# Packing the loaded register values of a graph-attention kernel in pairs, and giving ScalarE all compares of its steady part

### What is the reference?

```python
def conv(x, src, dst, qw, qb, kw, kb, vw, vb, sw, sb):      # two heads of 128
    q, k, v = (x @ qw + qb), (x @ kw + kb), (x @ vw + vb)   # each as (N, 2, 128)
    alpha = einsum('ehd,ehd->eh', q[dst], k[src]) / sqrt(128)
    ex = exp(alpha - segment_max(alpha, dst)[dst])
    w = ex / (segment_sum(ex, dst)[dst] + 1e-16)
    agg = segment_sum(w[:, :, None] * v[src], dst)
    return agg.mean(axis=1) + x @ sw + sb
h = conv(x, src, dst, layer 1) + x @ lin1_w + lin1_b
y = layernorm(x + conv(h, src, dst, layer 2) + h @ lin2_w + lin2_b)
```

### Which lines change?

Pairs of the ring places, and pairs of the node tiles for DVE, are stored in one 32-bit value (second number times a power of two, plus the first), and so are the node tile and the chunk count of a step for PE. The loads fetch half as many values, and shifts and masks of the registers take the numbers apart. Three more small vector instructions in the preparation make the packed rows. In the steady part no compare is DVE's any more; those after the last step_alpha stay.

```diff
@@ -42,7 +42,7 @@
 BC = 8
 GQ = 8
 S_SLOTS = 9
-DVE_EVERY = 6
+BIN_BASE, SLOT_BASE, COUNT_BASE = 32, 128, 32
 TAIL_SLOTS = 24
 NB = 3
 G = 4
@@ -64,6 +64,7 @@
 BLOCK_OF = tuple(j for j in range(NBLK) for _ in range(SIZES[j]))
 assert CHUNKS + BINS - 1 <= STEPS and STEPS % BC == 0 and STEPS % RB == 0
 SPAN = BINS - 1
+assert RING <= SLOT_BASE and BINS <= COUNT_BASE and BINS <= BIN_BASE and RB % 2 == 0
 assert RING > SPAN + max(SIZES) + S_SLOTS + 1 and CHUNKS < 4 * RING
 assert LATE_ROWS + 2 * (ROW_SETS - 1) < LATE_DST and LATE_MASKS + T_AHEAD + 2 <= MASK_TILE
 assert LATE_MASKS + 2 + BINS <= SIZES[0] + S_SLOTS
@@ -136,6 +137,7 @@
         wlin = tmp([2, F])
         bq_wide = tmp([P])
         qk_bias = tmp([2, CW])
+        bin_all = tmp([STEPS], i32)[0:1]
         tmp = lender(table_f[:, MASK_TILE:BINS, :].rearrange("p t c -> p (t c)"))
         dl_r = tmp([NBLK, P])[0:BLK]
         dl_rb = tmp([NBLK, P], bf16)[0:BLK]
@@ -173,9 +175,9 @@
         src_e = sb("src_e", [P, CT * P], i32)
         ring_f = sb("ring_f", [P, 3, CT])
         ndl_e = sb("ndl_e", [P, STEPS])
-        bin_i = sb("bin_i", [1, STEPS], i32)
-        tile_i = sb("tile_i", [1, STEPS, 2], i32)
-        slot_i = sb("slot_i", [1, STEPS], i32)
+        bin_i = sb("bin_i", [1, STEPS // 2], i32)
+        tile_i = sb("tile_i", [1, STEPS], i32)
+        slot_i = sb("slot_i", [1, STEPS // 2], i32)
         link = sb("link", [2, STEPS + 1])
         linkneg = sb("linkneg", [2, STEPS + 1])
         carry_f = sb("carry_f", [2, STEPS])
@@ -276,27 +278,30 @@
 
             return t[:, ::-1]
 
+        def pairs_of(etype, row, step, base, most):
+
+            _, v = nc.values_load_multi_w_load_instructions(
+                row[0:1, step // 2:(step + RB) // 2], engines=[etype], min_val=0, max_val=base * base - 1,
+                skip_runtime_bounds_check_because="two numbers below the base, by the staircase and the ring")
+            bits = base.bit_length() - 1
+            return [(v[k // 2] >> bits * (k % 2) & base - 1).with_bounds(min_val=0, max_val=most) for k in range(RB)]
+
         def bins_of(etype, step):
 
+            return pairs_of(etype, bin_i, step, BIN_BASE, BINS - 1)
+
+        def tiles_of(etype, step):
+
             _, v = nc.values_load_multi_w_load_instructions(
-                bin_i[0:1, step:step + RB], engines=[etype], min_val=0, max_val=BINS - 1,
-                skip_runtime_bounds_check_because="a step's bin is step - chunk, within 0..24 by the staircase")
-            return v
-
-        def tiles_of(etype, step):
-
-            _, v = nc.values_load_multi_w_load_instructions(
-                tile_i[0:1, step:step + RB, :].rearrange("o s v -> o (s v)"), engines=[etype], min_val=0, max_val=CHUNKS,
-                skip_runtime_bounds_check_because="a step's tile of nodes, within 0..24 by the staircase, and the number of "
-                                                  "chunks up to its own, 1..CHUNKS")
-            return [(v[2 * k].with_bounds(min_val=0, max_val=BINS - 1), (v[2 * k + 1] & 511).with_bounds(min_val=1, max_val=CHUNKS)) for k in range(RB)]
+                tile_i[0:1, step:step + RB], engines=[etype], min_val=0, max_val=COUNT_BASE * (CHUNKS + 1) - 1,
+                skip_runtime_bounds_check_because="a step's tile of nodes, 0..24 by the staircase, and the number of chunks "
+                                                  "up to its own, 1..CHUNKS, times COUNT_BASE")
+            return [((x & COUNT_BASE - 1).with_bounds(min_val=0, max_val=BINS - 1),
+                     (x >> COUNT_BASE.bit_length() - 1 & 511).with_bounds(min_val=1, max_val=CHUNKS)) for x in v]
 
         def slots_of(etype, step):
 
-            _, v = nc.values_load_multi_w_load_instructions(
-                slot_i[0:1, step:step + RB], engines=[etype], min_val=0, max_val=RING - 1,
-                skip_runtime_bounds_check_because="a chunk's slot is its number modulo RING")
-            return v
+            return pairs_of(etype, slot_i, step, SLOT_BASE, RING - 1)
 
         def slots():
 
@@ -320,7 +325,7 @@
         by_dve = [False] * STEPS
         for a, _, cs in slots():
             for c in cs:
-                by_dve[c] = a is None or c % DVE_EVERY == 1
+                by_dve[c] = a is None
 
         def made(l, c, dve):
 
@@ -902,10 +907,15 @@
             V.tensor_copy(wkT[:, :, F], bk[:, :, :].rearrange("p l h -> p (l h)")).then_inc(S["wk_bias"], 1)
             V.tensor_copy(bq_wide, bq[:, 0, 0:1].to_broadcast([P, P])).then_inc(S["bq_ready"], 1)
             dve.wait_ge(S["prep_mm"], 2)
-            V.tensor_tensor(bin_i[:, :], step_f[0:1], bank_r[64:65, 0:STEPS], ALU.subtract)
-            V.tensor_tensor(tile_i[:, :, 0], step_f[0:1], bank_r[64:65, 0:STEPS], ALU.subtract)
-            V.tensor_scalar(tile_i[:, :, 1], bank_r[64:65, 0:STEPS], float(CHUNKS - 1), 1.0, ALU.min, ALU.add)
-            V.tensor_copy(slot_i[:, :], bank_r[96:97, 0:STEPS])
+            V.tensor_tensor(bin_all, step_f[0:1], bank_r[64:65, 0:STEPS], ALU.subtract)
+            V.tensor_scalar(tile_i[:, :], bank_r[64:65, 0:STEPS], float(CHUNKS - 1), float(COUNT_BASE), ALU.min, ALU.mult)
+            step(V.tensor_copy(slot_i[:, :], bank_r[96:97, 0:STEPS:2]))
+            V.scalar_tensor_tensor(out=tile_i[:, :], in0=tile_i[:, :], scalar=float(COUNT_BASE), in1=bin_all,
+                                   op0=ALU.add, op1=ALU.add)
+            V.scalar_tensor_tensor(out=bin_i[:, :], in0=bin_all[:, 1:STEPS:2], scalar=float(BIN_BASE), in1=bin_all[:, 0:STEPS:2],
+                                   op0=ALU.mult, op1=ALU.add)
+            V.scalar_tensor_tensor(out=slot_i[:, :], in0=bank_r[96:97, 1:STEPS:2], scalar=float(SLOT_BASE),
+                                   in1=slot_i[:, :], op0=ALU.mult, op1=ALU.add)
             V.tensor_tensor(firsts, bank_r[0:2, 0:STEPS], step128[0:2], ALU.subtract)
             copied(1, V.tensor_tensor(lasts, bank_r[32:34, 0:STEPS], step128[0:2], ALU.subtract))
```

### Where does the old version spend its time?

The page is one execution under the profiler, slowest core; times in us unless marked ns, Lnnn a source line. Parts: engine busy times, 40 slices in busy tenths (PEclk is TensorE's granted clock), DMA queues, the critical chain, the costliest instruction groups (busy, mean ns, idle before and its releaser), DMA issues.

```text
span 1190.5 us, 33715 instructions
## 1 busy us (share of the span) xinstructions
PE 970.2 (81%) x6792; PEld 772.3 (65%) x6792; DVE 989.7 (83%) x5262; ACT 790.6 (66%) x2594; POOL 755.7 (63%) x804
## 2 busy tenths in 40 slices
PE   4868888798988878889986777888887878788886
PEld 2546667676767667678753555666676767676775
DVE  5798888898989889888577686878898888898976
ACT  1456667686868778777254564667686869688756
POOL 7777677777777777700057777777777777776000
PEclk9988899998989999999897989899999999899989
DMA  5333233333323333200123332333333233232001
GB/s 141 82 79 90 78 82 79 79 91 80 88 74 88 81 81 89 72 24 2 36 76 79 80 85 76 81 81 84 78 89 79 79 82 88 72 86 60 1 1 55
DMA packets 51950, 87.14 MB, mean 73 GB/s; under 512 B 16699, under 2 KB 25169, under 8 KB 51761
## 3 DMA queue, kind: packets, MB, share of 16 engines
q0 software_dynamic: 25024, 51.30, 17.5%
q10 hardware_dynamic: 17280, 27.82, 8.5%
q1 hardware_dynamic: 9457, 5.87, 1.7%
HBM read 81.58 MB, written 3.34 MB: 71 GB/s over the span
## 4 chain that ended last, share of the span: by engine, by line
PE 27%; DVE 20%; issue 19%; POOL 17%; DMA 9%; ACT 3%; DVEq 3%; ACTq 0%; SPq 0%; POOLq 0%
POOL gathered L436 17%; PE ps L729 13%; DVE junk L1005 9%; PE ps L717 8%; DVE acc L1036 7%; DMA gathered<-h_rows,src_e 6%; DMA gathered<-in_x,src_e 3%; ACT whot L548 2%; PE ps L828 2%; PE ps L823 1%; DVEq L1005 1%; PE ps L812 1%; DVE apart L1016 1%; DVEq L1036 1%; PE ps L704 1%
## 5 line engine op out<-in xcount | busy, mean ns | idle before, releaser
L729 PE MATMUL ps<-gathered,whot 128*128 x3328 | 558.2, 295 | 75.7 <-ACT whot L548 52.9
L548 ACT ACTIVATE whot<-apart,below 128x128 f32<-128x128 bf16 x1664 | 554.2, 388 | 96.4 <-DVE apart L1016 69.3
L729 PEld LDWEIGHTS ps<-gathered,whot 128*128 128x128 f32 x3328 | 452.7, 199 | 142.5 <-issue 111.6
L717 PE MATMUL ps<-table,hot_t 128*128 x2496 | 441.1, 287 | 92.1 <-SPq L379 38.8
L1005 DVE SCALAR_TENSOR_TENSOR junk<-ps,gathered 128x129 f32<-128x129 f32 x1664 | 414.5, 287 | 93.8 <-PE ps L717 52.8
L436 POOL DMA_INDIRECT gathered<-in_x,src_e x391 | 376.6, 963 | 125.6 <-issue 81.1
L436 POOL DMA_INDIRECT gathered<-h_rows,src_e x391 | 374.6, 958 | 119.0 <-issue 77.7
L1036 DVE TENSOR_TENSOR acc<-ps,acc 128x258 f32 x832 | 352.2, 423 | 39.2 <-PE ps L729 24.8
L717 PEld LDWEIGHTS ps<-table,hot_t 128*128 128x128 bf16 x2496 | 251.4, 101 | 173.1 <-issue 132.4
L532 ACT ACTIVATE apart<-col_b,ndl_e 128x128 bf16<-128x128 bf16 x618 | 239.2, 387 | 0.0
L1005 DVE DVE_READ_ACCUMULATOR junk<-ps,gathered 128x1 f32 x1664 | 137.0, 82 | 0.4
(11 more groups left out here) (178 smaller groups left out, 560.9 us busy)
## 6 DMA issues: line engine op xcount, KB each, us to landing
dl_bc<-local_dst_rows ACTq DMA_DIRECT2D x102, 256.0 KB
gathered<-in_x,src_e POOLq DMA_INDIRECT x391
gathered<-h_rows,src_e POOLq DMA_INDIRECT x391
h_rows<-table SPq DMA_DIRECT2D x6, 256.0 KB, 2.3
out<-x_rows SPq DMA_DIRECT2D x6, 256.0 KB
dl_bc<-local_dst_rows SPq DMA_DIRECT2D x2, 256.0 KB
table<-in_L_gnn_q_w ACTq DMA_DIRECT2D x2, 128.0 KB
table<-in_L_gnn_k_w ACTq DMA_DIRECT2D x2, 128.0 KB
```

The lines of the kernel that those rows point to most:

```text
L548: last = nc.scalar.activation(whot[:, c % UN, h, :], apart[:, c % UN, :], ACT.Exp, scale=FAR, bias=below[:, j % 2, h, o:o + 1])
L717: last = nc.tensor.matmul(bank_t[n % NB][:, 0:CW], hot_t[:, n // BC % 2, t % BC, :], table[:, bass.ds(b, 1), part, :].rearrange("p o c -> ...
L729: last = nc.tensor.matmul(bank_u[n % NB][:, h * C1:(h + 1) * C1], whot[:, c % UN, h, :], gathered[:, bass.ds(slot, 1), :].rearrange("p o c ...
```

### How long did it take before?

| what | value |
|---|---|
| time, median of 3 runs (range) | 1192.14 us (1189.16 to 1196.53) |
| profiled execution: time, span | 1192.31 us, 1190.5 us |
| busy, share of the span: PE, PEld | 970.2 us (81%), 772.3 us (65%) |
| busy: DVE, ACT, POOL | 989.7 us (83%), 790.6 us (66%), 755.7 us (63%) |
| 350 to 450 us, busy: PE, DVE, ACT | 83.74 us, 89.54 us, 77.00 us |
| chain that ended last, by engine | PE 27%, DVE 20%, issue 19%, POOL 17%, DMA 9% |
| mean granted clock of TensorE | 0.936 |

### Did it help?

Change in run time: +10.5%.

The change makes the kernel slower by a tenth: 1314.98 us (1312.84 to 1319.21, 9 runs) against 1190.32 us, a ratio of 1.1047 with a 95% interval from 1.1028 to 1.1067. The profiled execution has a span of 1313.0 us at a mean granted clock of 0.953, against 0.936 before, so TensorE's clock is not the reason.

The account below looks back on a forecast made before the run. VectorE was taken to bound the kernel, with TensorE right behind. Up to 52 us of relief (compares 32 us, loads about 20 us), counted at 40%, about 21 us, gave 1171 us, range 1147 to 1196 us.

Parts of the forecast that it names:

- the engine that sets the pace: Steady part: VectorE, busy for 88%, is what everything waits for longest; TensorE about 84%, ScalarE about 76%.
- the prediction counted 32 us: Steady part: 124 compares at 259 ns each leave VectorE, at most 32 us of its work.
- TensorE's wait for the weighted one-hots: Steady part: TensorE waited 26.0 us in 450 us behind ScalarE's 32.7 us of waits for VectorE's compares, which ScalarE loses.
- The halved loads were to relieve VectorE of 20 us: VectorE's register loads: two thirds of its 15.2 us "issue" waits in 450 us go, about 20 us over both layers.
- The halved loads were to save TensorE 0.77 us in eight steps: TensorE's register loads: half the values, at about 64 ns a value, save 0.77 us in eight steps.
- The rival of the prediction: TensorE and VectorE queues: unpacking at each use costs net 30 ns in 832 steps, near 1210 us; slower by over 1%: 0.13.

### Why was the prediction wrong?

**The main cause.** The register operations that unpack the values stand on TensorE's own instruction queue, and that queue sets the pace of much of the steady part. The change adds 2912 of them, 3.5 a step. With one needless mask a step added to the kernel before, and nothing else, the time rose from 1189.62 to 1233.01 us, and with two from 1191.86 to 1280.79 us, 52 and 53 ns of kernel time an operation. With TensorE's loads put back to the unpacked form in the changed kernel, 1314.98 us fell to 1201.84 us; with VectorE's put back instead it fell only to 1308.99 us.

**The sum.** In the changed kernel with VectorE's loads put back to the unpacked form, TensorE's packing cost 117 us (1191.86 to 1308.99 us). By the price of the masks, 2912 operations at 53 ns are 154 us. Against this stand shorter loads. With tile and count alone packed for TensorE the kernel before lost 48.9 us (1189.62 to 1238.5 us), 40 us less than with the two masks, which are as many register operations; its load is shorter by 53.6 us in all. The load of ring places is shorter by 27 us in all, and what that gave was not measured by itself: from nothing to all of it, the sum is 114 to 87 us, so 3 to 30 us of the 117 stay open.

The trace gives the same sum in time of the queue. On TensorE's queue the next instruction starts 92 to 97 ns after each register operation, so the 2912 operations take 280 us of the queue, and the shorter loads take 80 us off: 200 us, of which the 117 are 59%. For one mask a step the same ratio is 56% (43.4 of 77 us), for two 58% (88.9 of 154 us), and for tile and count alone 45% (48.9 of 108 us). These are estimates from the trace's starts and the times. So about half or a little more of the time added to this queue came out as kernel time; the rest, it seems, fell where TensorE waited for something else. Why one kernel has 45% and the others 56 to 59% is left open.

**Step by step.**

- The prediction took VectorE for the engine that sets the pace, because it was busy for 88% and TensorE for 84%. This is the step from which the others went wrong. Busy shares leave out register work. The profile before had the sign: in the 450 us from 100 us on, TensorE's weight loads stood still for "issue" for 52.6 us ahead of step_u (the matmuls that sum the edges by node) and 35.3 us ahead of step_t (those that spread the rows to the edges), against 15.2 us ahead of VectorE's multiply-and-sum. The prediction left these out. With the compares alone moved, VectorE was busy for 18.9 us less over the whole kernel (the prediction counted 32 us), and the kernel was no faster.
- With the compares on ScalarE, TensorE's wait for the weighted one-hots was to shrink. Their number was right (124 moved), and so was it that ScalarE had room for them; the gain was not: with the compares alone moved the kernel took 1189.09 us, a ratio of 0.9987 (0.9966 to 1.0008). ScalarE's wait for VectorE's compares fell from 32.7 to 2.0 us in the 450 us, TensorE's wait for ScalarE only from 26.0 to 25.1 us.
- The halved loads were to relieve VectorE of 20 us. The durations were right (596 to 342 ns), the sum was wrong, since it put the operations that unpack at nothing. VectorE's packing, added to the moved compares with TensorE unpacked, cost 12.8 us (1189.09 to 1201.84 us).
- The halved loads were to save TensorE 0.77 us in eight steps. This was right (0.52 and 0.26 us), and about 40 of 53.6 us showed for the load of tiles and counts. But here too the forecast put the operations that unpack at nothing. The two loads together are 96 ns a step shorter on the queue, and the 3.5 operations take 337 ns a step there.
- The rival of the prediction, unpacking that costs more than the loads give, was the right mechanism, priced at a net 30 ns a step and 1210 us. The loss from TensorE's packing, 117 us over 832 steps, is 141 ns a step. One detail was wrong too: the values are unpacked once each (3744 register operations on TensorE, 2496 on VectorE), not at every use.

The Trainium skill bears on this in "Perfetto Trace Analysis", section "Sequencer Loop": an engine's sequencer reads one instruction after the other, pushes an engine instruction into a queue for the engine, and starts executing a control instruction in its own microcode. These runs agree, as far as register operations delay the weight loads behind them: in the 450 us, 72 waits for "issue" ahead of step_u's weight loads became 158 with one operation a step more and 208 with two.

### What carries over to other kernels?

Where an engine's instructions are short and many, count the register operations, the address set-ups and the loads between them as work of that engine, and look for "issue" ahead of its instructions: here that was the sign that the queue set the pace, and the busy share was not. Packing two numbers into one loaded value saves about 64 ns of the queue for each value not loaded, and each register operation that takes the numbers apart costs 92 to 97 ns of TensorE's queue. By these two figures it pays there only where the unpacking takes less than about two thirds of an operation for each value saved; here it took 3.5 operations for 1.5 values saved a step. Before moving work off an engine because another waits for it, look whether the engine at the end of the chain waits for that one.

### What did the runs show of the hardware?

- On TensorE's queue the next instruction starts 92 or 93 ns after a register mask that stands alone, and 96 or 97 ns after a shift and after the mask behind it, at the median, while the operation itself is recorded with 32 or 36 ns. In kernel time such an operation cost 52 to 53 ns, as much for the second one in a step as for the first, in a kernel whose busy share of PE was 81%.
- The median register load from SBUF took 333 ns for 4 values, 591 ns for 8 and 1105 ns for 16 on TensorE's queue: 64 ns a value and some 75 ns beside, by (1105 - 591) / 8 and 333 - 4 * 64.5. On VectorE's queue it was 342 ns for 4 and 596 ns for 8.
- PE's busy time rose from 970.2 to 1072.3 us with the same 6792 matmuls, at a higher granted clock (0.953 against 0.936). Needless register masks do the same: with nothing added but one a step it was 999.9 us, and with two 1030.8 us at the granted clock of before (0.936). So idle time between instructions got into PE's busy time. The ends of matmuls are modelled in this profile, which may be how; that was not isolated.
